# Reciprocals on VectorE written as logarithm and exponential on ScalarE, in an eight-core attention and feed-forward layer

## The edit

The softmax's reciprocal of the row sums is computed as exp(-ln(sum)) by two ScalarE activations, and VectorE's product waits for the second of them. The layer norm's reciprocal and square root are computed as exp(-0.5 ln(var)), also by two ScalarE activations. A semaphore value that stood for the end of the reciprocal now stands for the end of the product.

```diff
@@ attn_l @@
         st["lmm"] = S.n("tC")
-        S.op("vector", lambda e, ps=ps, lv=lv: e.reciprocal(
-            lv[:, :], ps[:, :]), wait=[("tC", st["lmm"])])
-        st["recip"] = S.n("vC")
+        S.op("scalar", lambda e, ps=ps, lv=lv: e.activation(
+            lv[:, :], ps[:, :], AF.Ln), wait=[("tC", st["lmm"])])
+        S.op("scalar", lambda e, lv=lv: e.activation(
+            lv[:, :], lv[:, :], AF.Exp, bias=0.0, scale=-1.0))
+        st["recip"] = ("cC", S.n("cC"))
         S.op("vector", lambda e, pb=pb, lv=lv: e.tensor_mul(
-            pb[:, :], pb[:, :], lv[:, :]))
+            pb[:, :], pb[:, :], lv[:, :]), wait=[st["recip"]])
         st["pnorm"] = ("vC", S.n("vC"))
@@ attn_o @@
-        blk_oevac[b] = [("cC", S.n("cC")), ("vC", st["recip"])]
+        blk_oevac[b] = [("cC", S.n("cC")), ("vC", st["pnorm"][1])]
@@ emit_ln_chain @@
-        S.op("vector", lambda e: e.reciprocal(tmp1[:, :], tmp2[:, :]))
         v_r = S.n("vC")
+        S.op("scalar", lambda e: e.activation(
+            tmp1[:, :], tmp2[:, :], AF.Ln), wait=[("vC", v_r)])
         S.op("scalar", lambda e, rstd_t=rstd_t: e.activation(
-            rstd_t[:, :], tmp1[:, :], AF.Sqrt), wait=[("vC", v_r)])
+            rstd_t[:, :], tmp1[:, :], AF.Exp, bias=0.0, scale=-0.5))
         c_rstd = S.n("cC")
```

## The computation

```python
def _layernorm(x, axis=-1, eps=1e-5):
    m = jnp.mean(x, axis=axis, keepdims=True)
    v = jnp.var(x, axis=axis, keepdims=True)
    return (x - m) / jnp.sqrt(v + eps)
...
# attention: blocks of 128 tokens, 16 heads of 64
x = lax.conv_general_dilated(inputs, conv_w, ...) + conv_b      # 3 taps, 4096 -> 3072
q, k, v = jnp.split(x, 3, axis=-1)
qh = jnp.einsum('btd,dhe->bthe', q, wq) + bq                    # kh, vh likewise
scores = jnp.einsum('bqhe,bkhe->bhqk', qh * scale, kh)
scores = jnp.where(causal, scores, NEG_INF)
p = jax.nn.softmax(scores, axis=-1)
o = jnp.einsum('bhqk,bkhe->bqhe', p, vh)
o = jnp.einsum('bqhe,hed->bqd', o, wo) + bo
attn = o @ proj_w + proj_b
...
x = _layernorm(x + attn)
x = _layernorm(x + x @ W.T + b + low_rank_experts(x))
```

## The kernel as it stood

| what | us |
|---|---|
| lower and higher of two timed runs | 2766.07, 2944.14 (median 2855.11) |
| profiled execution, its own time | 2765.76 |
| profiled execution, span of the slowest core | 2764.2 |
| TensorE matmuls, busy | 1974.1 |
| VectorE, busy | 345.5 |
| ScalarE, busy | 310.6 |
| GpSimd, busy | 385.3 |

### One profiled run, no edit

How to read it: one execution, slowest core, us unless ns; L and a number is a source line. 1 busy time by engine, 2 the same in 40 slices (tenths; PEclk the granted TensorE clock), 3 DMA queues, 4 the chain that set the end, 5 groups by cost and what they waited for, 6 DMA issues and landing times.

```text
span 2764.2 us, 20162 instructions; the slowest of 8 cores (2752.4 to 2764.2 us)
## 1 busy us (share of the span) xinstructions
PE 1974.1 (71%) x8591; PEld 857.1 (31%) x8762; DVE 345.5 (13%) x174; ACT 310.6 (11%) x458; POOL 385.3 (14%) x296
## 2 busy tenths in 40 slices
PE   0599999999999999941545554544278888888820
PEld 0244444444444444421211121111033333333300
DVE  0000000000000000067440011000510000000068
ACT  0000000000000000211322232222001111111110
POOL 1122122122121110000000000000420000000048
PEclk9999999999999999965766687666599999999965
DMA  9888988988987982120312234223165656656524
GB/s 141 82 77 76 93 77 78 93 77 78 92 77 71 87 72 31 30 31 0 65 34 61 60 69 80 58 55 59 30 58 49 62 49 58 55 52 61 46 81 163
DMA packets 481614, 184.52 MB, mean 67 GB/s; under 512 B 432883, under 2 KB 457587, under 8 KB 481268
## 3 DMA queue, kind: packets, MB, share of 16 engines
q0 software_dynamic: 461504, 148.93, 53.7%
q1 hardware_dynamic: 20020, 34.28, 4.0%
HBM read 315.32 MB, written 16.78 MB: 120 GB/s over the span
## 4 chain that ended last, share of the span: by engine, by line
PE 65%; DMA 10%; DVE 7%; ACT 6%; POOL 6%; issue 5%; another core or an unknown queue 0%; ACTq 0%; POOLq 0%; DVEq 0%; SPq 0%
PE psB L335 17%; PE psA L335 16%; PE psA L978 16%; PE psA L770 7%; DMA xjit<-xT 6%; DVE linv L550 4%; DMA cwb<-cw 3%; POOL ob L1067 2%; POOL ob L1063 2%; ACT sqtmp L1010 1%; ACT sqtmp L806 1%; ACT xjb L748 1%; PE psA L392 1%; PE psB L392 1%; PE psA L986 1%
## 5 line engine op out<-in xcount | busy, mean ns | idle before, releaser
L335 PE MATMUL psA<-xb,cwb 128*128 128x512 bf16 x2258 | 498.0, 380 | 101.5 <-DMA cwb<-cw 99.0
L335 PE MATMUL psB<-xb,cwb 128*128 128x512 bf16 x2258 | 496.6, 379 | 4.4 <-DMA cwb<-cw 2.0
L335 PEld LDWEIGHTS psA<-xb,cwb 128*128 128x128 bf16 x2304 | 223.7, 97 | 374.5 <-issue 100.9
L335 PEld LDWEIGHTS psB<-xb,cwb 128*128 128x128 bf16 x2304 | 223.4, 97 | 276.8 <-issue 2.4
L298 POOL DMA_DIRECT2D cwb<-cw x144 | 164.8, 1174 | 844.7 <-PE psA L335 414.8
L770 PE MATMUL psA<-a1b,wsB 128*128 128x512 bf16 x253 | 107.2, 599 | 9.5 <-ACT sqtmp L806 8.7
L978 PE MATMUL psA<-x1bA,wsA 128*128 128x512 bf16 x503 | 112.5, 379 | 1.7 <-DMA wsA<-Wt 1.3
L978 PE MATMUL psA<-x1bA,wsB 128*128 128x512 bf16 x501 | 112.5, 379 | 0.6
L822 PE MATMUL psB<-sqtmp,ones_s 128*128 128x512 bf16 x31 | 17.3, 559 | 128.3 <-ACT sqtmp L806 128.0
L854 DVE TENSOR_TENSOR tmp<-tmp,tmp 128x512 f32<-128x512 f32 x4 | 2.8, 692 | 820.6 <-ACT tmp L849 820.5
L770 PE MATMUL psA<-a1b,wsA 128*128 128x512 bf16 x250 | 100.3, 568 | 3.7 <-ACT xjb L748 2.5
(11 more groups left out here) (166 smaller groups left out, 1601.4 us busy)
## 6 DMA issues: line engine op xcount, KB each, us to landing
cwb<-cw POOLq DMA_DIRECT2D x144, 512.0 KB, 22.2
xjit<-xT SPq DMA_DIRECT2D x64, 256.0 KB, 2.7
wsA<-Wt POOLq DMA_DIRECT2D x16, 1024.0 KB, 11.8
wsB<-Wt POOLq DMA_DIRECT2D x16, 1024.0 KB, 11.6
outT<-ob SPq DMA_DIRECT2D x64, 256.0 KB, 2.1
xb<-xT POOLq DMA_DIRECT2D x4, 2052.0 KB, 45.5
wsA<-projw POOLq DMA_DIRECT2D x8, 1024.0 KB, 9.6
wsB<-projw POOLq DMA_DIRECT2D x8, 1024.0 KB, 9.5
```

Of the source, the lines that this page charges most:

```text
L335: return e.matmul(pbank(bank), buf[:, (w * 32 + dc) * 128:(w * 32 + dc + 1) * 128], xb[:, dc * (T + 2) + tokc * 512 + w: dc * (T + 2) + to ...
```

## Timing with the edit

Change in run time: -3.0%.

| kernel | median us (lowest to highest) | ratio to before, 95% interval |
|---|---|---|
| before | 2767.74 (2763.70 to 2946.97) | |
| after | 2687.17 (2683.32 to 2943.49) | 0.9696 (0.9660 to 0.9732) |

The kernel became 80.6 us faster, 3.0%. In some executions of either kernel the cores of one die run at a lower clock and take longer, which gives the high ends of the table; the ratio leaves these out.

A forecast was written before the change was run, and what follows sets the result against it. Each attention block was taken as a chain with VectorE's reciprocal its longest piece, TensorE waiting behind it. Savings 44.5 + 19.5 + 11 + 1.3 = 76 us off 2766 us give 2690 us, 8 in 10 between 2668 and 2716 us.

The forecast's parts named there:

- Blocks 0 to 4: Attention chains: two ScalarE passes of 4.0 us plus 0.1 us handover replace VectorE's 12.97 us reciprocal; 8.9 us less each, 44.5 us.
- ScalarE has room: Claim that ScalarE can take the passes: it waits for others in most of the attention stretch, its evictions for TensorE.
- Blocks 5 to 7: Attention blocks beside the projection loop, whose 8.75 us step covers part of the shorter chain; 5.5, 7 and 7 us, 19.5 us.
- TensorE's clock: Rival stated with the experiments: a higher granted clock over the whole kernel carries the gain; softmax alone then 2715 us or more.
- Layer norms: Four layer norms each lose a 3.35 us reciprocal and gain a 0.63 us pass: 2.7 us each, 11 us in all.
- the table load: Load ahead of the first square root, 1.28 us, goes if logarithm and exponential share a table; 1.3 us in the sum.
- The strongest way to miss: Logarithm and exponential in different tables: twelve chains pay two loads each, 31 us, 2721 us; ending within 2% given 0.16.

## Review

### Why the prediction was right, and which terms were mis-sized

The forecast was 2690 us, 76 us less than before, because the softmax's reciprocal stood on the path of each of eight blocks. The kernel took 2687.17 us, 80.6 us less. The main cause of the outcome is the one that was named: a VectorE reciprocal of 12.96 us became a logarithm and an exponential of 1.88 and 1.91 us on ScalarE, and this length was on the path. With the softmax's part of the change alone the kernel took 2700.11 us. With the reciprocal left on VectorE but cut to 3.36 us (a quarter of the columns, so that the other heads are divided by wrong sums) it took 2693.28 us, and with the pair left on ScalarE but stretched to 13.7 us it took 2761.91 us: length with the engine held fixed moves the time, a change of engine at about the old length does not. No large errors cancelled in the sum of the forecast: the stretches gave 46.7 us where 44.5 us were put down, 22.8 us where 19.5 us were, and 11.6 us where 12.3 us were.

- **Blocks 0 to 4, 8.9 us each, 44.5 us in all.** The chain from the start of the operation to the product shrank from 13.07 to 4.05 us, 9.0 us. The steps from block to block shrank by 9.0, 10.4, 10.4, 8.1 and 8.8 us, 46.7 us. The term held, but two effects of queue order were missed, of opposite sign. In blocks 1 and 2 the next block's mask (1.23 us, with its handovers 1.4 us) had stood ahead of the reciprocal in VectorE's queue and now runs beside the logarithm. In block 3 the logarithm stands behind the previous block's four evictions (2.64 us) in ScalarE's queue, and 0.9 us of the shorter chain is lost: the forecast had said that ScalarE has room, and here other work stood ahead in its queue. The kernel with the short reciprocal on VectorE has neither effect: 9.6 us in each of these three steps.
- **Blocks 5 to 7, 5.5 + 7 + 7 us, because the projection loop covers part of the shorter chain.** This was the term that was sized too low: the three steps gave 9.0, 8.0 and 7.9 us, and 2.1 us went back behind the last product, 22.8 us instead of 19.5 us. The loop did cover part of it. TensorE's waits for the products of blocks 5, 6 and 7 were 12.1, 8.0 and 7.5 us before (medians of the cores); after, they are 4.1 us, nothing and nothing, so that behind block 6 the loop alone sets the pace: the step from product 6 to product 7 took 29.91 us after and, with the short reciprocal on VectorE, 30.07 us. Block 5, on which 5.5 us had been put, does not wait for the loop's transfers and gave most. It too lost something to ScalarE's queue: on core 1 after, its logarithm waits for two casts of the loop, which stand ahead of it (1293.10 to 1294.45 us, the logarithm at 1294.54 us), and so starts 2.55 us after the row sums begin; the reciprocal before started 1.56 us after them. TensorE's clock enters this step as well, and not alike on all cores: after, the step from product 4 to product 5 takes 17.7 us on three cores and 19.3 to 19.4 us on five. With the short reciprocal on VectorE it takes 16.1 us on five cores and 17.8 us on three, against 28.4 us before (median), so its median gain of 12.2 us is 9.6 us by the operation and 2.6 us by faster matmuls.
- **Layer norms, 11 us and 1.3 us for the table load.** Each chain was to lose a reciprocal of 3.35 us and gain a pass of 0.63 us. Confirmed in sum: the change of the layer norms alone brought 14.0 us, and their stretches in the kernel after add up to 4.0 + 1.8 + 5.8 = 11.6 us. Not evenly, though. The first gave 4.0 us, with the table load among it. The second's own operations, from the subtraction to the last pass, took 2.19 us instead of 4.93 us on every core, 2.7 us less; that the whole stretch to the first feed-forward matmul lost only 1.8 us lies in the rest of it, which differs between cores (from the last pass to that matmul 57.8 to 59.4 us before, 58.9 to 61.3 us after). With the change of the layer norms alone that stretch lost 98.16 - 95.68 = 2.5 us. The third and fourth, which run together at the end, gave 5.8 us up to GpSimd's first operation that applies them.
- **The strongest way to miss, two table loads of 1.28 us in each of twelve chains, 2721 us.** It did not happen. The profile after shows one load of 1.28 us in the kernel, ahead of the first eviction, and ScalarE goes from logarithm to exponential in 1232.25 - 1230.28 - 1.88 = 0.09 us. The Trainium skill ("ScalarE: Activation LUTs", section "Table sets: the hidden batching unit") says the same of these two functions: a logarithm and an exponential are in one set, and the square root is in another. The trace agrees, with one load after and two before.
- **TensorE's clock.** It rose with the gaps' going, but the gain does not come from there. The stage windows of core 1, before and after, from the first exponential to the end of the attention, give the busy time of TensorE's matmuls, its weight loads, VectorE, ScalarE and GpSimd, then the granted clock:

```profile
1211.00:1438.00 227.00, 83.06 (x432) 36.51 (x427) 131.81 (x24) 57.09 (x74) 3.49 (x4) 0.62 0.16 29
```

```profile
1211.00:1367.00 156.00, 80.66 (x431) 35.97 (x433) 28.15 (x16) 84.98 (x86) 3.50 (x4) 0.65 0.25 43
```

The granted clock went from 0.62 to 0.65 and TensorE's busy time from 83.06 to 80.66 us, 2.4 us of the 71 us that the stretch lost. VectorE's busy time fell by 131.81 - 28.15 = 103.7 us, which is eight reciprocals of 12.96 us, and ScalarE's rose by 27.9 us, some eight pairs of 3.79 us less what falls outside the windows. What the attention lost was not given back elsewhere: the rest of the first projection half (191.96 and 191.94 us) and the feed-forward (613.25 and 613.12 us) kept their lengths.

### What to carry to other kernels

An operation that is small in the share of busy time (VectorE had 13%) can be worth its whole length where a chain passes through it and no other work can be done meanwhile; read the chain of waits of that stage, and multiply the operation's shortening by the number of times it stands there. Two fast passes on an engine that waits can replace one slow pass, if both functions are served by the table that is already loaded; check the table loads in the profile after. When an operation changes its engine, go through both queues: what stood behind it on the old engine comes free (here 1.4 us in two blocks), and what stands ahead of it on the new one now delays it (0.9 and 1.0 us in two others).

### What was not expected of the hardware

TensorE's granted clock behind one and the same wait differs between the cores of one execution. With the short reciprocal on VectorE, TensorE waited 2.62 us for block 4's product on every core; the 16 matmuls of 512 columns behind it took 3.63 us on four cores, 4.5 us on one and 5.31 to 6.20 us on three. After the change it waited 3.19 us on every core; they took 3.63 us on two cores, 4.5 us on one and 5.31 to 5.71 us on five. Before the change it waited 12.22 us, and they took 5.62 to 6.78 us on all eight. The stage windows over these matmuls show the granted clock (the figure after GpSimd's busy time): on core 1 with the short reciprocal, before, and after, and then on core 3 after.

```profile
1281.10:1284.70 3.60, 3.60 (x21) 1.50 (x18) 0.00 (x0) 2.99 (x5) 0.00 (x0) 1.00 1.17 183
```

```profile
1327.90:1333.70 5.80, 5.80 (x18) 2.03 (x16) 0.00 (x0) 3.06 (x5) 0.00 (x0) 0.61 0.00 0
```

```profile
1282.30:1287.50 5.20, 5.20 (x17) 1.83 (x18) 0.00 (x0) 3.05 (x5) 0.00 (x0) 0.67 1.07 147
```

```profile
1284.30:1287.90 3.60, 3.60 (x20) 1.53 (x18) 0.00 (x0) 3.02 (x5) 0.00 (x0) 1.00 1.10 156
```

In the first and the last it is at its upper level, 2.4 GHz, throughout; in the other two TensorE spends part of the stretch at 1.2 GHz. Where the clock fell, the 16 matmuls of the kernel after took 5.31 - 3.63 = 1.7 us longer on four of the cores, and their step from block 4's product to block 5's was longer by as much (19.38 against 17.69 us). Why it fell on some cores and not on others, behind the same wait, is not shown.

VectorE's reciprocal costs by the column: 12.96 us for 2,048 columns and 3.36 us for 512, both read from PSUM, which is (12.958 - 3.358) / 1536 = 6.25 ns a column, where ScalarE's exponential, from 1.910 and 0.629 us for the same widths, both read from SBUF, costs 0.83 ns. Two passes on ScalarE therefore cost under a third of one reciprocal (3.79 of 12.96 us), and going from one of the two functions to the other cost no more than any two neighbours on that engine, 0.08 to 0.09 us.
